# Moving the low-part subtractions of the expert stage from GpSimd to VectorE

### Which function is being tuned?

```python
def _fused_linear(x, W, qa, qb, scale, w):
    out = x @ W.T
    a = jnp.einsum('th,krh->tkr', x, qa)
    b = jnp.einsum('tkr,khr->tkh', a, qb)
    mix = jnp.einsum('tkh,tk->th', b, w)
    return out + scale[None, :] * mix

def expert(muW, gW, gqa, gqb, gs, uW, uqa, uqb, us, dW, dqa, dqb, ds, w):
    xe = x + w @ muW.T
    gate = jax.nn.silu(_fused_linear(xe, gW, gqa, gqb, gs, w))
    up = _fused_linear(xe, uW, uqa, uqb, us, w)
    return _fused_linear(gate * up, dW, dqa, dqb, ds, w)

y = jnp.einsum('fth,tf->th', outs, scalar)
x = x + layernorm(y + shared_expert(x2))
```

### What does the change do?

Two functions are added to VectorE's part, which do the subtraction for a tile of inner rows and for the two low-rank activations of a pair. They are called for the four pairs' inner rows and for the low-rank activations of pairs 1 to 3; the same subtractions leave GpSimd's list. The shared expert's inner rows and the low-rank activations of pair 0 stay on GpSimd, as do all weight chunks and `lr_lo` of pairs 0 to 2.

```diff
+            def hidden_low(N, m, j):
+                dve.wait_ge(hid_high, N + 1)
+                tt(hid_lo[j][0:m, :], tmp[TMP[j]][0:m, :], hid_hi[j][0:m, :].bitcast(F32), ALU.subtract).then_inc(hid_low, 1)
+
+            def low_rank_low(p):
+                dve.wait_ge(lrg_high, p + 1)
+                tt(lrg_lo, tmp[1], lrg_hi.bitcast(F32), ALU.subtract).then_inc(lrg_low, 1)
+                dve.wait_ge(lru_high, p + 1)
+                tt(lru_lo, tmp[0], lru_hi.bitcast(F32), ALU.subtract).then_inc(lru_low, 1)
...
                 for j in range(2):
                     hidden(3 + q + j, WIDTH[j], j, pair_bank[j][1])
+                for j in range(2):
+                    hidden_low(3 + q + j, WIDTH[j], j)
                 for n in part_of(p, 1):
                     chunk_scale(n)
                 scaled(q + 2)
                 hidden(3 + q + 2, WIDTH[2], 2, pair_bank[2][1])
+                hidden_low(3 + q + 2, WIDTH[2], 2)
                 if p < PAIRS - 1:
                     low_rank(p + 1)
+                    low_rank_low(p + 1)
                 low_rank_down(p)
...
-            low_rank_rest(0)
+            low_rank_rest()
...
             for p in range(PAIRS):
                 for n in part_of(p, 0):
                     chunk_low(n)
-                for j in range(2):
-                    hid_rest(3 + 3 * p + j, WIDTH[j], j)
                 for n in part_of(p, 1):
                     chunk_low(n)
-                hid_rest(3 + 3 * p + 2, WIDTH[2], 2)
-                if p < PAIRS - 1:
-                    low_rank_rest(p + 1)
                 for n in part_of(p, 2):
                     chunk_low(n)
```

More of the change, by code:

```diff
@@ L1679, in hid_rest, with low_rank_rest @@
                 low(hid_lo[j][0:m, :], tmp[TMP[j]][0:m, :], hid_hi[j][0:m, :], hid_high, N, hid_low)
-            def low_rank_rest(p):
-                low(lrg_lo, tmp[1], lrg_hi, lrg_high, p, lrg_low)
-                low(lru_lo, tmp[0], lru_hi, lru_high, p, lru_low)
+            def low_rank_rest():
+                low(lrg_lo, tmp[1], lrg_hi, lrg_high, 0, lrg_low)
+                low(lru_lo, tmp[0], lru_hi, lru_high, 0, lru_low)
             def x2_scaled():
```

### What did one profiled run look like?

One profiled execution on the slowest core, in us unless ns is written; L12 is line 12 of the kernel. 1 busy time (PEld: TensorE's weight loads), 2 busy tenths in 40 slices (PEclk: granted clock), 3 DMA queues, 4 the chain that ended last, 5 costly groups with the idle time before them and its releaser, 6 DMA issues.

```text
span 253.7 us, 3387 instructions; the slowest of 8 cores (250.9 to 253.7 us)
## 1 busy us (share of the span) xinstructions
PE 217.5 (86%) x1206; PEld 148.6 (59%) x1206; DVE 144.7 (57%) x345; ACT 125.5 (49%) x215; POOL 93.0 (37%) x97
## 2 busy tenths in 40 slices
PE   7998522895999997798889999899999999999980
PEld 2644421393695894353545667495659565966770
DVE  1569977923988899997798216502431252213245
ACT  4047898508799870402695863434634363122100
POOL 4110420000000003066945585792868277421302
PEclk9999965798899999799999999999999999999996
DMA  5659910042006233012062057410370030000002
GB/s 131 189 181 286 332 57 1 0 101 57 0 0 158 47 104 78 0 22 89 1 155 64 3 139 204 105 36 0 104 215 0 0 101 0 3 0 0 0 0 83
DMA packets 13746, 19.31 MB, mean 76 GB/s; under 512 B 1697, under 2 KB 12066, under 8 KB 13730
## 3 DMA queue, kind: packets, MB, share of 16 engines
q1 hardware_dynamic: 13442, 18.97, 26.6%
q10 hardware_dynamic: 288, 0.14, 0.3%
HBM read 18.57 MB, written 0.52 MB: 75 GB/s over the span
## 4 chain that ended last, share of the span: by engine, by line
PE 41%; DVE 23%; ACT 16%; POOL 11%; issue 6%; DMA 3%; DVEq 0%; ACTq 0%; POOLq 0%
PE bank_yy L401 9%; PE bank_ab L401 8%; PE bank_g L401 8%; PE bank_u L401 7%; PE bank_d L401 5%; ACT acts L1310 5%; ACT late L1310 4%; DMA raw<-in_s_dqb 3%; PE bank_r L401 2%; POOL hid_lo L1650 2%; POOL down_lo L1650 2%; POOL rs L1650 2%; ACT L1314 2%; POOL raw L1650 1%; DVE raw L1112 1%
## 5 line engine op out<-in xcount | busy, mean ns | idle before, releaser
L1650 POOL TENSOR_TENSOR hid_lo<-tmp,hid_hi 128x512 fp32r<-128x512 f32 (+1 forms) x15 | 20.8, 1398 | 21.5 <-ACT hid_hi L1310 21.5
L1122 DVE TENSOR_TENSOR tmp<-tmp,bank_r 128x512 f32<-128x512 f32 (+1 forms) x12 | 8.2, 686 | 34.6 <-ACT tmp L1310 26.0
L1650 POOL TENSOR_TENSOR raw<-raw,gu_hi 128x480 f32<-128x480 f32 x16 | 20.5, 1300 | 9.6 <-ACT gu_hi L1310 9.6
L1650 POOL TENSOR_TENSOR sdown_lo<-raw,sdown_hi 128x512 fp32r<-128x512 f32 (+1 forms) x2 | 2.0, 1000 | 57.2 <-DVE late L966 57.2
L401 PE MATMUL bank_u<-late,wg 128*128 128x512 f32 x16 | 11.3, 848 | 12.1 <-ACT late L1310 8.0
L1650 POOL TENSOR_TENSOR var_eps<-mv,powers 128x2 f32<-128x2 f32 (+1 forms) x10 | 3.6, 363 | 45.9 <-DVE mv L818 45.9
L1310 ACT ACTIVATE hid_hi<-tmp 128x512 fp32r<-128x512 f32 (+1 forms) x15 | 9.3, 632 | 20.7 <-DVE tmp L1130 20.6
L401 PE MATMUL bank_g<-idle_w 128*128 128x512 f16 x53 | 14.1, 413 | 3.9 <-DVE late L1006 2.6
L1144 DVE TENSOR_TENSOR lr_d<-bank_d,wrep 128x512 f32<-128x512 f32 x4 | 2.8, 692 | 20.5 <-PE bank_d L401 20.5
L401 PE MATMUL bank_yy<-down_hi,hid_hi 128*128 128x256 f32 (+1 forms) x48 | 13.6, 284 | 0.7 <-POOL hid_lo L1650 0.7
L1310 ACT ACTIVATE gu_hi<-raw 128x480 fp32r<-128x480 f32 x16 | 8.7, 590 | 11.0 <-DMA raw<-in_w_gu 11.0
(11 more groups left out here) (361 smaller groups left out, 680.0 us busy)
## 6 DMA issues: line engine op xcount, KB each, us to landing
late<-in_w_gu SPq DMA_DIRECT2D x16, 240.0 KB, 4.6
raw<-in_w_gu SPq DMA_DIRECT2D x16, 240.0 KB, 3.3
early<-in_x SPq DMA_DIRECT2D x3, 512.0 KB, 5.7
raw<-in_w_down SPq DMA_DIRECT2D x4, 256.0 KB, 3.7
raw<-in_w_qb SPq DMA_DIRECT2D x4, 224.0 KB, 3.5
raw<-in_s_qb SPq DMA_DIRECT2D x4, 224.0 KB, 3.6
raw<-in_w_sgu SPq DMA_DIRECT2D x4, 176.0 KB, 7.5
raw<-in_w_dqa SPq DMA_DIRECT2D x4, 160.0 KB, 2.2
```

Source lines behind the costliest of these rows:

```text
L1122: tt(t[0:m, :], t[0:m, :], bank_r[0:m, :], ALU.mult).then_inc(srep_taken, 1)
L1650: return nc.gpsimd.tensor_tensor(out, a, b_, op)
```

### How long did it take before?

| what | us |
|---|---|
| median of 3 runs (lowest to highest) | 255.09 (254.84 to 263.22) |
| profiled execution, own time | 255.5 |
| profiled execution, span of the slowest core | 253.7 |
| spans of the eight cores | 250.9 to 253.7 |
| TensorE busy | 217.5 (86%) |
| VectorE busy | 144.7 (57%) |
| ScalarE busy | 125.5 (49%) |
| GpSimd busy | 93.0 (37%) |

### What did the forecast say?

The prediction took TensorE to set the pace in the expert pairs. Gains of 0.6 us (last pair), 1.0 (pair 0) and 0.4 (pairs 1 and 2) sum to 2.0, so 255.1 us becomes 253.1 us, between 251.7 and 254.9.

### Faster or slower?

The kernel now needs 0.78% less time.

The changed kernel took 254.12 us (median of 13 runs, 252.63 to 271.26) beside 255.9 us for the kernel before (13 runs, 254.79 to 267.8). The ratio is 0.9922 with a 95% interval of 0.990 to 0.9945: 2.0 us (1.4 to 2.6) of 255.1 us, within 2%. The profiled execution took 252.88 us, its slowest core's span is 251.0 us.

What follows compares the result with a forecast made beforehand.

Steps and rivals of the forecast that it cites:

- TensorE sets the pace: Expert pairs: TensorE bounds; it waits for moved subtractions at pair 0's and the last pair's third tile and pair 2's low-rank input.
- The low-rank activations of pairs 1 to 3 buy nothing: Low-rank activations of pairs 1 to 3: ready well before their products, so moving their subtractions to VectorE should gain nothing.
- Pairs 1 and 2 give 0.4 us together: Pairs 1 and 2: qb_lo ends some 0.7 us earlier, TensorE is done 0.1 to 0.4 us before the wait; gain 0.4 us.
- Last pair 0.6 us: Last pair, third inner tile: subtraction takes 0.69 us on VectorE instead of 1.30 on GpSimd, shortening the chain by 0.6 us.
- Pair 0 gives 1.0 us: Pair 0: chunk scales ending earlier give 0.8 us, the third tile's own subtraction 0.6 us; counted as 1.0 us.
- The other side: VectorE's chunk scales and third tile start late, delaying TensorE about 0.6 us in each of three pairs: about 256.3 us; no separate chance.

### Why the sum of the prediction was right and its terms were not

The main cause: TensorE waited for GpSimd's list at four places (the third inner tile of the first and of the last pair, and the weight chunks at the end of pairs 1 and 2), and the change shortened the list ahead of each. Of the 2.0 us, 1.2 us come from pairs 1 and 2 (25.72 to 25.23 us and 25.95 to 25.23 us between the starts of the pairs' low-rank down results). There the subtractions of two inner tiles stood ahead of the next pair's weight chunks, for which TensorE stopped. Leaving both tiles on GpSimd and doing the second one after the chunks gave the same 1.2 us. The other 0.8 us come from the third inner tile: 0.43 us in pair 0 and 0.35 us in the last pair.

- *TensorE sets the pace, and the chain shows GpSimd's subtractions holding it up in three places only.* It was four: the chunks ahead of the next pair's input held TensorE up in pair 2 too, by more than in pair 1, under the label "issue". After the change the four are gone, but for a rest of 0.13 us in pair 0, where 0.57 us were lost before.
- *The low-rank activations of pairs 1 to 3 buy nothing.* Right: moved alone they left every stage as it was (25.7, 25.95 and 19.21 us).
- *Pairs 1 and 2 give 0.4 us together, since TensorE is done only 0.1 to 0.4 us before the wait.* This step failed by a factor of three: they gave 1.2 us. The prediction took the idle time from the label on the first matmul and the ends of the matmuls before it. The shown end of a matmul is later than the moment when the next can start (0.39 us long, 0.23 us apart), so a label of 0.21 us stood for a loss of 0.49 us, and one of 0.47 us, put down to no releaser at all, for 0.72 us. That second stop hung on GpSimd's list too: it went when the list was put in another order. Why TensorE started 0.30 us after `qb_lo` there, and only 0.05 us after it in pair 1, stays open. The step also found `qb_lo` 0.7 us earlier, where it came about 1.3 us earlier (186.82 - 171.32 = 15.50 us after the pair's first `lr_d` before, 184.42 - 170.21 = 14.21 us after).
- *Last pair 0.6 us, nothing else being in the way.* Failed: 0.35 us. The 0.6 us is what the subtraction itself lost, 1.30 to 0.69. TensorE had 2.8 us of work on the other two tiles meanwhile and had stood for only 0.25 us.
- *Pair 0 gives 1.0 us, counted from 0.8 us by chunk scales that GpSimd no longer slows down and 0.6 us by the third tile's own subtraction.* Failed on six of eight cores, where the gain (first `lrg_hi` to first down product) was 0.43 us. There VectorE's second chunk scale ended 15.4 us after the first `lrg_hi` before and 15.9 us after the change, so the third tile's scaling on VectorE started later than before, not earlier: 160.60 - 143.51 = 17.09 us on core 2, 160.05 - 143.45 = 16.60 before. There GpSimd's own list set the pace, as the kernel before shows on core 2, three groups on end:

```profile
156.71 3.32 POOL L1650 TENSOR_TENSOR hid_lo<-tmp,hid_hi 128x512 fp32r<-128x512 f32 x2 [1.43 <-ACT hid_hi L1310]
159.98 2.55 POOL L1650 TENSOR_TENSOR dqb_lo<-raw,dqb_hi 128x512 fp32r<-128x512 f32 x2
162.47 1.30 POOL L1650 TENSOR_TENSOR hid_lo<-tmp,hid_hi 96x512 fp32r<-96x512 f32 x1
```

  After, on core 2, VectorE does both kinds:

```profile
156.72 1.29 DVE L1134 TENSOR_TENSOR hid_lo<-tmp,hid_hi 128x512 fp32r<-128x512 f32 x2
157.93 0.68 DVE L1112 TENSOR_TENSOR raw<-raw 128x512 f32<-128x512 f32 x1
...
162.70 0.69 DVE L1134 TENSOR_TENSOR hid_lo<-tmp,hid_hi 96x512 fp32r<-96x512 f32 x1 [0.70 <-ACT hid_hi L1324]
```

  Moving the third tile alone shortened pair 0 by 0.5 us; moving the first two alone made it 0.2 us longer. The account was drawn from core 5, one of the two cores where pair 0 took 21.4 us, and on those two it holds: the second scale ended 16.6 to 16.7 us after the first `lrg_hi`, with 15.9 after the change, so the 0.8 us are there, and the stage is 1.4 us shorter, more than the 1.0 counted. On the other six the scale met GpSimd's two tiles as well (0.82 to 1.59 us instead of 0.69), but came ahead of the second one, which waited for it. That a chunk landing late made those two late is read from the rows and was not tried by itself.
- *The other side: VectorE stands still for ScalarE's high parts and starts its scales late.* It does stand, 0.70 us for the third tile, and two subtractions beside GpSimd took 1.40 us instead of 1.29. But in pair 1 its chunk scale ended at the same distance from the pair's first `lr_d` as before (12.35 against 12.41 us), since it took 0.61 us instead of 1.05, and TensorE never waited for it. In pair 0 the scales do end 0.5 us later on six cores. That cost shows where the first two tiles alone are moved, as the 0.2 us above; in the whole change the shorter third tile covers it.

So 0.6 + 1.0 + 0.4 and the measured 0.35 + 0.43 + 1.2 both make 2.0: the total is right by luck, because one term that was too small covers two that were too large.

### What carries over to other kernels?

Measure a stop of TensorE by the distance between the starts of its matmuls against the same stream undisturbed, not by the idle label: here the labels 0.21 and 0.47 stood for 0.49 and 0.72 us. When an engine's list is late for one consumer, look at what stands ahead of the late item and whether its own consumer is in a hurry: changing the order gave here, without moving work, 1.2 of the 2.0 us that moving 18 instructions gave. And read a stage on all cores before a term of it is sized; the slowest core may have its own story.

### What did the runs show of the hardware?

VectorE and GpSimd hold each other up when both subtract or multiply tiles in SBUF. Two chunk scales of the same form on core 0 of the kernel before:

```profile
154.32 0.68 DVE L1112 TENSOR_TENSOR raw<-raw 128x512 f32<-128x512 f32 x1
...
156.14 1.82 DVE L1112 TENSOR_TENSOR raw<-raw 128x512 f32<-128x512 f32 x1 [1.00 <-DMA raw<-in_s_dqb]
```

The second fell into GpSimd's two tiles (154.55 to 157.41 us) and took 1.1 us longer. The other way round, GpSimd's two tiles took 3.32 us on core 2, where one tile with no VectorE work beside it takes 1.29 us. VectorE's products that read one operand from PSUM stayed at 0.68 us beside GpSimd (on core 0 at 159.13 us, with GpSimd at `dqb_lo` from 157.35 to 160.34 us). The Trainium skill, "SBUF — State Buffer", section "Who interferes with whom", states that a VectorE instruction with two SBUF inputs contends with a GpSimd instruction that reads SBUF, that the ports they share are an exclusive lock, and that issue order decides which of the two is blocked. The trace agrees: 0.68 us of work and 1.1 us of waiting, which is no more than one of GpSimd's subtractions (1.30 us).

A stop of TensorE costs more than its idle time: the first product behind it held up the next by 0.08 to 0.11 us more than in an undisturbed stream, in the three stops measured at products of 512 columns (0.34, 0.31 and 0.34 us apart instead of 0.23).
